# GpSimd's first two row scatters of a tile without the wait for the values matmuls

**Trace summary.** How to read it: one execution, slowest core, us unless ns; L and a number is a source line. 1 busy time by engine, 2 the same in 40 slices (tenths; PEclk the granted TensorE clock), 3 DMA queues, 4 the chain that set the end, 5 groups by cost and what they waited for, 6 DMA issues and landing times.

```text
span 471.1 us, 14650 instructions
## 1 busy us (share of the span) xinstructions
PE 431.3 (92%) x3878; PEld 382.9 (81%) x3879; DVE 294.6 (63%) x1018; ACT 313.1 (66%) x816; POOL 246.2 (52%) x290
## 2 busy tenths in 40 slices
PE   5888899999999679899999999999999999999990
PEld 4666677787677467789999999999999999999990
DVE  1646889888989965855555555655555555555560
ACT  1247877887788855557667766766676677667740
POOL 3224476777677667452324445555453535443553
PEclk9989999999999955999999999999999999999996
DMA  7245367766688934254332445543343334333323
GB/s 232 98 119 150 91 182 204 191 186 191 203 223 240 258 105 126 75 116 75 56 54 47 64 64 69 73 70 57 56 70 62 55 53 73 64 39 36 35 27 33
DMA packets 41722, 49.73 MB, mean 106 GB/s; under 512 B 6387, under 2 KB 32995, under 8 KB 41668
## 3 DMA queue, kind: packets, MB, share of 16 engines
q1 hardware_dynamic: 27028, 33.93, 27.0%
q0 software_dynamic: 14640, 15.16, 19.8%
HBM read 30.83 MB, written 18.23 MB: 104 GB/s over the span
## 4 chain that ended last, share of the span: by engine, by line
PE 70%; DVE 12%; issue 7%; POOL 4%; ACT 3%; DMA 2%; POOLq 1%; DVEq 0%; ACTq 0%; SPq 0%
PE bank L567 24%; PE bank L601 15%; PE bank L577 13%; PE bank L474 4%; PE bank L552 3%; PE bank L480 2%; PE bank L499 2%; POOL routed_rows L1487 1%; PE bank L500 1%; ACT p_spread L822 1%; PE bank L543 1%; PE bank L522 1%; DMA wtok_sb<-w_tok 1%; DVE stats L1148 1%; POOL p_pair L1523 1%
## 5 line engine op out<-in xcount | busy, mean ns | idle before, releaser
L567 PE MATMUL bank<-rT,w_now 128*128 128x128 f32 x912 | 120.0, 282 | 2.0 <-ACT rT L822 2.0
L567 PEld LDWEIGHTS bank<-rT,w_now 128*128 128x128 f32 x912 | 110.7, 193 | 7.8 <-ACT rT L822 2.7
L860 ACT ACTIVATE k_spread<-bank,w_now 128x128 f32<-128x128 f32 x231 | 68.1, 372 | 57.1 <-PE bank L577 57.1
L1575 POOL DMA_INDIRECT out_rows<-x_sb,row_to x40 | 64.5, 1614 | 72.7 <-DVE x_sb L1264 32.2
L822 ACT ACTIVATE w_now<-w_sb 128x1158 f32 x77 | 89.9, 1170 | 14.1 <-ACT k_spread L860 6.5
L1241 DVE TENSOR_TENSOR v_sb<-bank,w_now 128x384 f32<-128x384 f32 x77 | 42.9, 558 | 77.4 <-PE bank L577 58.8
L601 PE MATMUL bank<-w_sb,p_spread 128*128 x474 | 84.4, 327 | 0.4 <-DVE x_sb L1264 0.3
L1487 POOL DMA_INDIRECT routed_rows<-packet,row_i x64 | 64.1, 1002 | 28.6 <-issue 14.0
L601 PEld LDWEIGHTS bank<-w_sb,p_spread 128*128 128x128 f32 x474 | 76.0, 190 | 1.3 <-issue 1.1
L1254 DVE SCALAR_TENSOR_TENSOR p_spread<-k_spread,v_sb 128x384 f32<-128x384 f32 x79 | 44.2, 560 | 33.4 <-ACT k_spread L860 29.8
L577 PE MATMUL bank<-rT,w_now 64*128 64x128 f32 x912 | 61.6, 281 | 0.0
(11 more groups left out here) (239 smaller groups left out, 652.4 us busy)
## 6 DMA issues: line engine op xcount, KB each, us to landing
x_sb<-patches SPq DMA_DIRECT2D x16, 384.0 KB, 3.5
w_sb<-w SPq DMA_DIRECT2D x32, 192.0 KB
w_sb<-w SPq DMA_DIRECT2D x16, 288.0 KB
w_sb<-w SPq DMA_DIRECT2D x64, 48.0 KB
wtok_sb<-routed_rows SPq DMA_DIRECT2D x25, 106.0 KB, 2.1
out_rows<-h SPq DMA_DIRECT2D x16, 96.0 KB
routed_rows<-zero_row SPq DMA_DIRECT2D x13, 106.0 KB
x_sb<-routed_rows SPq DMA_DIRECT2D x10, 106.0 KB, 2.4
```

Of the source, the lines that this page charges most:

```text
L567: last = mm(dst[:, c * P:(c + 1) * P], w[:, a:a + P], t[:, part, :], start=(start and c == 0), stop=(not start and c == ICH - 1))
L860: last = nc.scalar.activation(gate_act[b][:, a:a + P], ps_glu[b][:, a:a + P], ACT.Silu, bias=weights_of(j, buf)[:, GLU_B + c:GLU_B + c + 1 ...
L1575: G.indirect_dma_start(out=out, out_offset=bass.IndirectOffsetOnAxis(ap=row_to[:, b % NY:b % NY + 1].bitcast(U32), axis=0), in_=y_out[b % ...
```

**Old kernel.**

| | before |
|---|---|
| median of 3 runs | 474.62 us (474.13 to 476.05) |
| profiled execution, its own time | 473.11 us |
| its span | 471.1 us |
| TensorE (PE) busy | 431.3 us, 92% |
| VectorE (DVE) busy | 294.6 us, 63% |
| ScalarE (ACT) busy | 313.1 us, 66% |
| GpSimd (POOL) busy | 246.2 us, 52% |
| routing scatters, L1487, 64 of them | 64.1 us busy, 28.6 us idle before them |
| PE, DVE, POOL busy in 115 to 135 us | 18.97, 17.41, 15.16 us of 20 |
| PE, DVE, POOL busy in 155 to 175 us | 13.88, 14.96, 12.88 us of 20 |
| granted clock in 115 to 135, 155 to 175, 175 to 195 us | 1.00, 0.72, 0.69 |

**Computes.**

```python
h = patches @ W.T + b                          # 2048 x 768 -> 2048 x 192
h = h + attention(layernorm(h))                # rope, causal, 12 heads of 16
t = rmsnorm(layernorm(h))
g = t @ gate_w.T + gate_b                      # 16 experts
top_vals, top_idx = top_k(g, 4); route_w = softmax(top_vals)
y_e = swiglu(t @ mlp1_w[e].T + mlp1_b[e]) @ mlp2_w[e].T + mlp2_b[e]
out = h + sum over the 4 chosen experts of route_w * y_e
```

**Patch.** In the GpSimd step, the wait for `pv_done` of the tile in stage 3 ahead of the first two scatters of the tile in stage 6 is left out. The scatters keep their own waits, for the row numbers, the weights and the token numbers.

```diff
                 if 0 <= now and not drained:
-                    pool.wait_ge(s["pv_done"], tile(3) + 1)
                     scatter(now, 0, 2)
```

**Outcome.** Faster: a run takes 0.54% less time than it did.

The changed kernel takes 471.45 us (median of 20 runs, 469.60 to 474.06), the kernel before 474.38 us beside it (20 runs, 470.88 to 476.75). The ratio is 0.9946, with a 95% interval of 0.9926 to 0.9966: about 2.6 us faster, between 1.6 and 3.5.

The account below looks back on a forecast made before the run. A loop through TensorE and VectorE was taken to set the token tiles' pace, GpSimd almost without slack; up to 1.4 us in steps and 0.9 in the drain summed to 0 to 2.3, likeliest 1.2: 473.4 us, range 470.8 to 475.8 (8 in 10).

Parts of the forecast that it names:

- a shift of the clock: Drain: a shift can move the lower-clock stretch (0.72 and 0.69 in 155 to 195 us) either way; most of the range.
- What would move: GpSimd, ten token-tile steps: about 0.9 us of each scatter wait (12.2 us in all) goes; the division comes next in queue.
- How much lies on the path in the steps: VectorE in the token-tile steps: at most its whole wait for the divided probabilities, 1.4 us in four steps, comes back.
- The drain: Where the tiles drain, scatters to roots (149.47 to 153.41 us): up to 0.9 us once, if nothing else is as late.
- Passing it on: Everything behind the token tiles, the expert stage, should begin earlier by as much as the sum, 0 to 2.3 us.
- The way to the other side: Scatters beside VectorE's next-tile normalisation slow it 0.35 us in ten steps, giving 478.1 us; given little; slower by over 0.5%: 0.14.

**Why the prediction was right in its place and too small in its size.**

The forecast was 473.4 us, 1.2 us less than before, from a sum of 0 to 2.3 us, with a range of 470.8 to 475.8 us. Measured were 471.45 us and, by the ratio, 2.6 us less: inside the range, but above the sum. That the time lies inside it is owed to the width of the range, which was there for a shift of the clock that did not come, and not to the sum.

The main cause, as the runs show it, accounts for 2.21 of the 2.59 us by which the two traces differ up to the last values matmuls: the wait kept GpSimd's two scatters ahead of the division of the probabilities until the values matmuls of the step were done. The division then came 3.15 to 3.56 us after VectorE's normalisation of the next tile (L1063); without the wait it comes at 2.25 to 2.33, as soon as the inverse sums are there. VectorE's transposition of the divided probabilities came later by 0.06 to 0.49 us in each of nine steps, and with it all that VectorE does up to the next normalisation, which in both kernels follows 5.07 to 5.10 us behind the transposition's start (some 0.35 us more in two steps). Those steps take 83.28 us instead of 85.49. With the scatters and the roots of the norms left early, and only the division put back behind one scatter, they took 84.96 us; with the division made to wait until 3.80 us, they took 92.53 us, 2.64 of it by a lower clock. The roots, which the same wait held back, came next: with idle work on GpSimd ahead of them and the division left early the nine steps took 84.89 us. By its single steps, an earlier division with the roots as late as before would have left the long steps at some 9.47 us (an estimate). They came down from 9.6 to 9.17 us, so the gain needed both to come earlier.

- *What would move.* It was said that about 0.9 us of each of GpSimd's waits for the values matmuls (12.2 us in ten steps) would go and that the division would be the first to profit. The division starts 0.8 to 1.3 us earlier. Right.
- *How much lies on the path in the steps.* The forecast took VectorE's recorded wait for the division, 1.4 us in four steps, as the most that could come back. This is the term that was mis-sized: 2.21 us came back. The steps of tiles 7, 9, 11 and 14, with a recorded wait of 0.30 to 0.41 us each, became 0.41 to 0.50 us shorter, 1.77 us together; the other five became 0.08 to 0.10 us shorter, 0.44 us together, with no wait recorded. In those the transposition started 0.52 to 0.56 us after the rope product (L1076) began, and 0.46 to 0.47 us after the change. In the trace, the records of VectorE's operations overlap, mostly by up to 0.1 us, so an operation that could have begun within the overlap shows no idle time. The one step read for the forecast was such a one: the rope product ended at 123.05 us and the transposition began at 123.03, 0.02 us of overlap; in the step of the same tile after the change it is 0.09 us (123.34 and 123.25). That VectorE could not take the divided probabilities sooner was wrong there by 0.07 us. The Trainium skill, in Perfetto Trace Analysis (Per-instruction lifecycle), says that the time of semaphores and of fetching operands lies outside the reported window of an instruction. The trace is in line with that: the rows with 0.30 to 0.41 us of idle time stand for steps that lost 0.41 to 0.50.
- *The drain.* Up to 0.9 us was allowed once, where the tiles drain; from the normalisation of the last tile to the last values matmuls it gave 0.38 us. Before, GpSimd ran there from scatter to scatter to the roots of a tile's second norm, for which it was free at 153.13 us. After the change it begins them at 152.49 us, after a wait of 1.15 us for VectorE's statistics: the next engine was close behind. With the wait left out only in the last three steps, 0.22 us had come back at the next tile's roots, and the other 0.16 us, there at the first roots, go with the wait in the step ahead. In the trace, those 0.22 us are gained in VectorE's work between the first roots and the second, where two short operations took 0.25 and 0.29 us before and 0.18 and 0.17 us then; why is not shown.
- *Passing it on.* That the expert stage would begin earlier by as much held, and that a shift of the lower clock in the drain could add or take some did not show in these two traces. The granted clock from 150 to 200 us is 0.76 in both, and from the last values matmuls to the end it took 301.75 and 302.04 us: nothing was given back or won there that can be told from noise. In other runs the clock did shift: where it fell earlier in the drain, the drain took some 0.3 us longer.
- *The way to the other side.* Scatters beside VectorE's normalisation were feared to slow it by 0.35 us a step. It took 0.37 us beside a scatter after the change and 0.37 without one before. The ground given for this, that VectorE's operations in the trace of before are no longer beside a scatter than without one, was not right throughout: the scaling of the top weights took 0.31 to 0.34 us in five steps, 0.7 to 0.8 us after a scatter's start, and 0.22 in the others. After the change it takes 391 ns on average instead of 276, and the inverse of the sums 278 instead of 221. Both lie ahead of VectorE's wait for the rope product's matmuls, and cost the step nothing.

**What to carry to other kernels.**

An idle engine is not a free one: look at what stands behind a wait in that engine's queue, and ask who waits for that. Where two engines end within a tenth of a microsecond of each other, compare the distances between fixed marks over many steps; here the recorded wait was 1.4 us and the time lost 2.2. To test whether a late result matters, exchange two entries of a queue or add a dependency; idle work on an engine brings effects of its own.

**What the runs showed of the hardware that was not expected.**

Work of GpSimd on the on-chip memory can stop VectorE. With three idle multiplications on GpSimd (0.5 us each, two inputs read from SBUF), VectorE's product onehot_w, also with two inputs in SBUF, took up to 2.16 us instead of 0.22, and rinv_own up to 0.97 instead of 0.18; beside the scatters, which GpSimd also issues, onehot_w took 0.23 us at most in the traces of before and after, and rinv_own 0.25. The Trainium skill, in SBUF — State Buffer (Who interferes with whom, and Summary: rules for kernel authors), says that a VectorE instruction with two SBUF inputs contends with a GpSimd instruction that reads SBUF, and that the second to issue is blocked until the first is done. The trace agrees with the contention, with the 2.16 us. The order it does not bear out: by its records the product began 0.17 us ahead of the first multiplication, and it ended only behind all three, in the division.

A longer step can be followed by one that TensorE's lower clock makes longer still. Windows of the run in which the division waited (us; then the busy us of TensorE's matmuls, its weight loads, VectorE, ScalarE and GpSimd; then granted clock, DMA share, GB/s):

```profile
70.00:72.00 2.00, 1.38 (x12) 0.92 (x6) 1.84 (x11) 0.69 (x2) 1.65 (x7) 1.00 0.60 144
72.00:74.00 2.00, 1.37 (x28) 0.99 (x27) 1.93 (x8) 1.07 (x5) 1.65 (x2) 0.86 1.06 307
74.00:76.00 2.00, 2.00 (x10) 1.59 (x9) 1.61 (x11) 1.54 (x6) 0.96 (x1) 0.50 0.93 170
76.00:78.00 2.00, 2.00 (x10) 1.34 (x9) 0.41 (x1) 2.00 (x6) 0.00 (x0) 0.79 0.73 243
78.00:80.00 2.00, 2.00 (x15) 2.00 (x14) 1.37 (x4) 0.76 (x4) 1.61 (x3) 1.00 0.00 0
```

TensorE was busy for 1.38 and 1.37 of 2 us, then its clock fell to 0.50 (1.2 GHz) and came back to 1.00 (2.4 GHz) within about 6 us; the step took 11.22 us instead of 9.90. The same happened once after a step of 10.04 us in the run that kept the wait in the full steps (10.59 us in place of 9.25 in the trace of before), but not after the step of 10.04 us in the trace of before. In two runs, that one and the one with the third scatter ahead of the division, the clock also fell ahead of the nine steps, at about 53 us, after a step of ordinary length (9.29 and 9.30 us). So the length of a step alone does not decide it, and what does is not shown. The longest of these steps in the trace of the changed kernel is 9.54 us. Whether fewer such falls are a part of the gain of the 20 runs stays open; the 2.59 us of the two traces do without them.
